# Fourteen stores per batch row of an attention stage move from ScalarE's DMA queue to SyncE's

## The chip, the cores and the metric

The kernel runs on one core of a Trainium2 chip. The metric is the device time of one execution in microseconds (us), lower is better; a figure is the median of several runs.

## The reference

The input x has 16 batch rows of 512 tokens with 128 features. It is layer-normalised to xn, and the output is x + attention(xn) + ffn(xn). The attention has 16 heads of width 8 and relative positions clipped at 20 both ways:

```python
q, k, v = proj(Wq, bq), proj(Wk, bk), proj(Wv, bv)      # (B, 16, 512, 8)
idx = jnp.clip(pos[None, :] - pos[:, None], -20, 20) + 20
attn1 = jnp.einsum('bhqd,bhkd->bhqk', q, k)
attn2 = jnp.einsum('bhqd,qkd->bhqk', q, rel_k[idx])
attn = jax.nn.softmax((attn1 + attn2) / scale, axis=-1)
x = einsum('bhqk,bhkd->bhqd', attn, v) + einsum('bhqk,qkd->bhqd', attn, rel_v[idx])
out = x.transpose(0, 2, 1, 3).reshape(B, S, E) @ Wo.T + bo
```

The ffn half is a second attention with 4 heads (shared keys and values of width 32) and a mixture of 8 experts, top 2, with a shared expert.

## The kernel before

Three stages run one after the other: `attend` (the attention above), `mix` (the second attention) and `experts`. The change touches `attend` alone, which ends near 1480 us of the execution.

`attend` works on batch rows b = 0 to 15. A row is cut into 16 units (`u`), 4 for each tile `t = u // 4` of 128 queries; a unit holds four (32 queries x 4 heads) blocks of scores. In a unit, TensorE computes the scores of a pair of blocks (L455), VectorE adds the relative window and takes the negated maximum (L631, L666), ScalarE takes the exponential with the row sum (L834) into one of four buffers `probs[u % 4]`, and TensorE transposes these in the next unit (L467), ScalarE (L808) and VectorE (L648) copying the transposes out of three PSUM banks that all such jobs use in turn (`b_pt`, `JOBS`). Attended values are accumulated three units later (L489).

The relative part goes through scratch memory in HBM. SyncE (SP), which computes nothing, issues in program order:

- after each unit, the store of a band of the probabilities (L376, two DMAs, semaphores `p_out`); ScalarE may write that buffer again, four units later, only after they landed
- at u = 1, 5, 9, 13, `read_features`: it waits for the four units' stores of the tile to land (L299) and reads the band back skewed (`left` L305, `feat` L311, four DMAs each); GpSimd (POOL) folds it (L936 to L945), TensorE transposes it at the next u that is a multiple of 4 (L502)
- at u = 2, 6, 10, 14, `load_win`: four DMAs (L293) of the query-times-relative-key products `scr["qr"]`, two tiles ahead
- spread over u = 3 to 12 (`SPREAD`, 18 DMAs, L275), the next row's split queries and keys from `scr["parts"]`; at u = 4 its `left_of` (L283)

The next but one row (`n = b + LEAD`, `LEAD = 2`) is prepared in the same loop (`prep` on every engine). For that row ScalarE copies the products with the relative keys from PSUM at u = 10, 11, 14, 15 (`read_qr`: L724 into `QR0`, L725 into `QR[t % 2]`, two buffers for four tiles t = 0 to 3), and the bf16 parts of q and k (`high`, `middle`). In the kernel before, ScalarE's own queue issues the stores of these: `store_qr` (L731, 320 KB each) at u = 11, 12, 15 and at u = 0 of the next row, `store_parts` (L744, three of 128 KB) at u = 10 and u = 15, and `store_first` (L739, four of 8 KB) at u = 1. The lowest parts, made on GpSimd, are stored by SP in `prep_rest` (L331). SP also loads X of the next prepared row at u = 12 (L253) and stores the finished y (L365, u = 11).

Rows -2 and -1 (`lead`) only prepare rows 0 and 1. SP does row -2's `prep`, then `prep_rest(0)`, the first loads of `left_of`, window and all 18 of q and k, a few margins, `load_win(0, 1)`, and only then enters `rows(sp, row)`, of which row -1 is the first.

`read_qr` guards its buffer with a semaphore for each of the two:

```python
need(act, out_qr[t % 2], n, 8 * NT, 16 * (t // 2))   # t = 2 waits for the store of t = 0 alone
```

Of the kernel before, what the change touches and what calls it, by code (L numbers as in the profile page):

```python
# [21 lines left out]
B, S, E = 16, 512, 128  # L22
NT = S // P
H, HD = 16, 8
MAX_REL = 20
QBLK = 32
NQB = P // QBLK
# [20 lines left out]
NJ = 4  # L48
# [24 lines left out]
LEAD = 2  # L73
# [42 lines left out]
def attend(nc, w, scr):  # L116
# [11 lines left out]
    with ExitStack() as ctx:  # L128
# [6 lines left out]
        def sem(name):  # L135
            return ctx.enter_context(nc.semaphore("a_s_" + name))
# [42 lines left out]
        QR0 = sb("qr_first", [P, NT, H])  # L179
# [27 lines left out]
            "stats_ok", "mv_ok", "rstd_add", "rstd_ok", "x_less", "xn_ok"))  # L207
        hi_ok, rest_ok, mid_ok, lo_ok = ([sem(f"{n}{c}") for c in range(3)] for n in ("hi_ok", "rest_ok", "mid_ok", "lo_ok"))
        t2_ok = sem("t2_ok")
        out_xn, out_sp, out_0 = sem("out_xn"), sem("out_sp"), sem("out_0")  # L210
        out_qr = [sem(f"out_qr{k}") for k in range(2)]
        bo_ok = sem("bo_ok")

        def need(eng, sm, b, per_row, c):

            value = b * per_row + c
            if not (isinstance(value, int) and value <= 0):
                eng.wait_ge(sm, value)
# [9 lines left out]
        def job_read(eng, b, job):  # L228

            need(eng, pt_ev[bank_of(job)], jobs_before(b, job, bank_of(job)), 1, 1)  # L230
# [17 lines left out]
        def _(sp):  # L248
# [3 lines left out]
            def load_x(n):  # L252
                sp.dma_start(X[:], w["x"][n].rearrange("(t p) e -> p t e", p=P)).then_inc(x_in, 16)  # L253
# [61 lines left out]
            def prep(b, u):  # L315

                n = b + LEAD
                if n >= B:
                    return
                if u == 4:  # L320
                    sp.wait_ge(xn_ok, n + 1)
                    sp.dma_start(scr["xn"][n], X[:]).then_inc(out_xn, 16)
                if u == 12 and n + 1 < B:
                    job_done(sp, b, (3, "xt", 0))
                    sp.wait_ge(out_xn, 16 * n + 16)
                    load_x(n + 1)

            def prep_rest(n):
                for k in range(3):
                    sp.wait_ge(lo_ok[k], n + 1)  # L330
                    sp.dma_start(scr["parts"][n, k, 2], SP[k][2][:]).then_inc(out_sp, 16)  # L331

            def row(b, s, m, first=False, tail=False, lead=False):
                last = isinstance(b, int) and b == B - 1
                for u in range(12 if tail else UNITS):
# [4 lines left out]

                    if not tail and u % 4 == 2 and not (last and t >= NT - 2):
                        if t == 1 and not last:
                            for k in range(2):
                                sp.wait_ge(out_qr[k], 8 * NT * (b + 2))
                                sp.sem_inc(room, 1)
                        load_win(b + (t >= NT - 2), (t + 2) % NT)
                    if u % 4 == 1 and not (first if u == 1 else tail):
                        read_features(b, u)
# [34 lines left out]
            for u in range(UNITS):  # L383
                prep(-LEAD, u)
            prep_rest(0)
            for k in range(2):
                sp.wait_ge(out_qr[k], 8 * NT)
            sp.wait_ge(out_0, 16 * NQB)
            sp.wait_ge(out_sp, PART_STORES)
            load_left(0, 0)  # L390
# [321 lines left out]
        def _(act):  # L712
# [3 lines left out]
            def read_qr(b, u, t):  # L716
                n = b + LEAD
                for hf in range(2):
                    job = (u, "qr", hf)
                    bank = b_pt[bank_of(job)][:, 0, 0:G * FAR].rearrange("p (h r) -> p h r", r=FAR)  # L720
                    job_done(act, b, job)
                    need(act, out_qr[t % 2], n, 8 * NT, 16 * (t // 2))
                    need(act, out_0, n, 16 * NQB, 0)
                    nc.scalar.activation(QR0[:, t, hf::2], bank[:, :, 0], ACT.Copy)  # L724
                    nc.scalar.activation(QR[t % 2][:, hf::2, :], bank, ACT.Copy).then_inc(pt_ev[bank_of(job)], 1)  # L725

            def store_qr(b, t):
                n, u = b + LEAD, (10, 11, 14, 15)[t]
                for hf in range(2):
                    job_read(act, b, (u, "qr", hf))  # L730
                act.dma_start(scr["qr"][n * NT + t], QR[t % 2][:].rearrange("p h r -> p (h r)")).then_inc(out_qr[t % 2], 16)  # L731

            def store_first(b):
                n = b + LEAD
                for hf in range(2):
                    job_read(act, b, (15, "qr", hf))
                for i in range(NQB):
                    rows_of = QR0[i * QBLK:(i + 1) * QBLK].rearrange("p t (g h) -> p (t g) h", h=NJ)
                    act.dma_start(scr["qr0"][n, :, :, i], rows_of).then_inc(out_0, 16)  # L739

            def store_parts(n, c, done):
                for k in range(3):
                    act.wait_ge(done[k], n + 1)
                    act.dma_start(scr["parts"][n, k, c], SP[k][c][:]).then_inc(out_sp, 16)  # L744

            def high(n, k):
                need(act, out_sp, n, PART_STORES, 0)
# [5 lines left out]

            def prep(b, u):
                n = b + LEAD
                if -LEAD < b < B - 1 and u == 0:
                    store_qr(b - 1, NT - 1)
                if -LEAD < b < B - 1 and u == 1:
                    store_first(b - 1)
                if n >= B:  # L760
                    return
                if u in (11, 12, 15):
                    store_qr(b, (11, 12, 15).index(u))
                if u == 10:
                    store_parts(n, 0, hi_ok)
                if u == 15:
                    store_parts(n, 1, mid_ok)
                if u == 3:
                    job = (3, "xt", 0)
                    job_done(act, b, job)  # L770
# [1019 lines left out]
```

## Time and profile before

| what | value |
|---|---|
| median of 3 runs | 2381.51 us (2380.97 to 2386.8) |
| the profiled execution, its time | 2381.51 us |
| its span, first to last instruction | 2379.7 us |
| busy: TensorE, VectorE, ScalarE, GpSimd | 2097.2, 1854.2, 1591.6, 1030.8 us |
| ScalarE's DMA queue (q10) | 56832 packets, 34.09 MB |
| SP's DMA queue (q1) | 514102 packets, 190.53 MB |

Times in the profile are microseconds from the span's start, unless marked ns. DVE is VectorE, ACT ScalarE, PE TensorE's matmuls, PEld its weight loads, POOL GpSimd. A q behind an engine's name (SPq, ACTq) is its instruction queue, where DMAs are issued. In brackets stands the idle time ahead of an instruction and what ended it; "issue" is idle time with no releaser in the profile. The DMA share is the mean busy share of the 16 DMA engines.

### The profile page before, as it was taken

To read this page: it belongs to the slowest core of one execution; us is meant where nothing else is said; L and a number is where in the kernel's file an instruction comes from. 1 tells how busy PE (TensorE), PEld (TensorE's weight loads), DVE (VectorE), ACT (ScalarE), POOL (GpSimd) and SP (SyncE) were. 2 spreads that over 40 slices of the span, in tenths; PEclk is the share of its full clock that TensorE was granted. 3 is DMA by queue.
4 is the path that set the end of the run, shared out by engine and by line. 5 is a ranking of instruction groups with operands and counts; after the bars stand their busy time and mean duration, and the time that the engine had idled before them with its cause. 6 is when DMAs were issued, how large, how long until landed. Compare 5 with 4: busy or idle time off the path is not lost. (4 is left out here: it accounts for less than half of the span.)

```text
span 2379.7 us, 77272 instructions
## 1 busy us (share of the span) xinstructions
PE 2097.2 (88%) x27816; PEld 1436.8 (60%) x27816; DVE 1854.2 (78%) x4151; ACT 1591.6 (67%) x4178; POOL 1030.8 (43%) x1270
## 2 busy tenths in 40 slices
PE   3498898889888899889898887699999969999999
PEld 1366666666666666666666665366666636665665
DVE  1388889889988988988988986477676647777777
ACT  2387888888888888888888875477777642232222
POOL 3346656656665665665666553010010013333331
PEclk7699999999999999999999998699999979999999
DMA  3355655656665665665665543000100020100100
GB/s 115 97 126 136 158 141 136 155 150 134 149 151 143 137 151 137 140 159 135 135 159 145 119 107 60 27 28 27 35 31 26 26 72 27 31 26 26 38 28 18
DMA packets 571232, 228.63 MB, mean 96 GB/s; under 512 B 465590, under 2 KB 543030, under 8 KB 566326
## 3 DMA queue, kind: packets, MB, share of 16 engines
q1 hardware_dynamic: 514102, 190.53, 33.7%
q10 hardware_dynamic: 56832, 34.09, 4.8%
q8 instruction: 191, 3.13, 0.6%
q14 instruction: 107, 0.88, 0.1%
HBM read 129.61 MB, written 94.90 MB: 94 GB/s over the span
## 5 line engine op out<-in xcount | busy, mean ns | idle before, releaser
L834 ACT ACTIVATE a_probs<-a_bank_s,a_neg_max 128x512 f32<-128x512 f32 x1024 | 698.2, 694 | 140.2 <-DVE a_neg_max L666 138.2
L666 DVE TENSOR_REDUCE a_neg_max<-a_bank_s 128x2 f32<-128x1024 f32 x512 | 627.0, 1225 | 55.3 <-ACT a_probs L834 0.9
L467 PE MATMUL a_bank_pt<-a_ident,a_probs 128*128 128x128 f32 x4096 | 589.1, 283 | 69.5 <-ACT a_feat_t L849 38.8
L467 PEld LDWEIGHTS a_bank_pt<-a_ident,a_probs 128*128 128x128 f32 x4096 | 439.4, 142 | 204.7 <-issue 93.3
L808 ACT ACTIVATE a_probs_t<-a_bank_pt 128x512 f32<-128x512 f32 x512 | 311.6, 609 | 95.8 <-PE a_bank_pt L467 77.8
L648 DVE COPY a_probs_t<-a_bank_pt 128x512 f32<-128x512 f32 x512 | 350.3, 684 | 17.1 <-PE a_bank_pt L467 7.2
L489 PE MATMUL a_bank_o<-a_probs_t,a_v 128*32 128x128 f32 x8192 | 277.9, 276 | 1.7 <-DVE a_probs_t L648 0.3
L1557 ACT ACTIVATE e_gate<-e_bank_g 128x512 f32<-128x512 f32 x144 | 85.9, 597 | 274.9 <-PE e_bank_g L1496 274.9
L489 PEld LDWEIGHTS a_bank_o<-a_probs_t,a_v 128*32 128x32 f32 x8192 | 209.7, 110 | 55.3 <-issue 50.5
L631 DVE TENSOR_TENSOR a_bank_s<-a_bank_s,a_win 128x144 f32<-128x144 f32 (+2 forms) x640 | 161.2, 271 | 99.0 <-PE a_bank_s L455 95.8
L956 POOL TENSOR_TENSOR a_win<-a_raw,a_band 128x1152 f32<-128x1152 f32 x64 | 168.7, 2637 | 159.8 <-issue 81.4
L834 ACT ACTIVATION_READ_ACCUMULATOR a_probs<-a_bank_s,a_neg_max 128x1 f32 x1024 | 215.8, 211 | 0.0
L455 PE MATMUL a_bank_s<-a_kl,a_q 48*32 48x204 bf16 (+14 forms) x3840 | 154.6, 271 | 66.9 <-ACT a_probs L834 42.4
L1504 PEld LDWEIGHTS e_bank_y<-e_w,e_hid 128*128 128x128 f32 x1152 | 149.4, 192 | 95.2 <-issue 56.5
L1246 DVE TENSOR_REDUCE m_neg_max<-m_bank_s 128x2 f32<-128x1024 f32 x128 | 156.7, 1225 | 61.6 <-PE m_bank_s L1210 54.4
L1343 ACT ACTIVATE m_probs<-m_bank_s,m_neg_max 128x512 f32<-128x512 f32 x256 | 173.4, 682 | 13.4 <-DVE m_neg_max L1246 5.2
L1309 POOL TENSOR_TENSOR m_rms<-m_rms,m_pows 128x4 f32<-128x4 f32 x16 | 16.1, 1008 | 370.2 <-DVE m_rms L1259 370.2
L1219 PEld LDWEIGHTS m_bank_pt<-m_ident,m_probs 128*128 128x128 f32 x1024 | 112.5, 143 | 99.7 <-issue 83.4
L455 PEld LDWEIGHTS a_bank_s<-a_kl,a_q 48*32 48x32 bf16 x3840 | 59.9, 89 | 185.3 <-issue 171.8
L1504 PE MATMUL e_bank_y<-e_w,e_hid 128*128 128x128 f32 x1152 | 156.0, 279 | 16.1 <-DVE e_hid L1666 16.1
L936 POOL TENSOR_TENSOR a_left<-a_left,a_keep 128x512 f32<-128x512 f32 x64 | 81.6, 1275 | 204.0 <-DMA a_left<-scr_probs 203.9
L455 PE MATMUL a_bank_s<-a_k,a_q 48*32 48x512 bf16 (+15 forms) x4096 | 166.0, 289 | 0.0
(167 smaller groups left out, 3552.2 us busy)
## 6 DMA issues: line engine op xcount, KB each, us to landing
scr_probs<-a_probs SPq DMA_DIRECT2D x512, 72.0 KB, 3.0
a_raw<-scr_qr SPq DMA_DIRECT2D x256, 96.0 KB
scr_qr<-a_qr ACTq DMA_DIRECT2D x64, 320.0 KB, 4.1
a_feat<-scr_probs SPq DMA_DIRECT2D x256, 78.0 KB, 2.6
a_left<-scr_probs SPq DMA_DIRECT2D x256, 64.0 KB, 2.4
scr_parts<-a_sp ACTq DMA_DIRECT2D x96, 128.0 KB
scr_parts<-a_sp SPq DMA_DIRECT2D x48, 128.0 KB
a_q<-scr_parts SPq DMA_DIRECT2D x32, 192.0 KB
```

The lines of the kernel that those rows point to most:

```text
L455: ins = nc.tensor.matmul(b_s[g * QBLK:(g + 1) * QBLK, p, a:z], Q[s][par:par + ROWS, half, at:at + QBLK], keys[s][par:par + ROWS, half, a:z ...
L467: ins = nc.tensor.transpose(b_pt[bank_of(job)][:, 0, t * P:(t + 1) * P], probs[(u - 1) % 4][:, j, MAX_REL + t * P:MAX_REL + (t + 1) * P], ...
L489: ins = nc.tensor.matmul(out, V[s][:, V_SLOTS.index((edge, kt)), j, hh * 24:hh * 24 + 32], blocks[:, :, :, kt * P + j * QBLK:kt * P + (j + ...
L631: ins = nc.vector.tensor_tensor(near, near, bass.AP(own.tensor, own.offset, [own.ap[0], [step, n], [1, z - a]]), ALU.add)
L648: nc.vector.tensor_copy(probs_t[(u - 1) // 2 % 2][:, spot(u - 1, PLACES[j]), :], b_pt[bank_of(job)][:, 0, :]).then_inc(pt_ev[bank_of(job)], 1)
L666: nc.vector.tensor_reduce(neg_max[:, 2 * pair:2 * pair + 2], b_s[:, 2 * pair:2 * pair + 2, :], AX.X, ALU.max, negate=True).then_inc(max_ok, 1)
L808: nc.scalar.activation(probs_t[(u - 1) // 2 % 2][:, spot(u - 1, PLACES[j]), :], b_pt[bank_of(job)][:, 0, :], ACT.Copy).then_inc(pt_ev[bank ...
L834: nc.scalar.activation(probs[u % 4][:, j, MAX_REL:MAX_REL + S], b_s[:, j, :], ACT.Exp, bias=neg_max[:, j:j + 1], accum_out=sums[:, t, PLAC ...
L956: nc.gpsimd.tensor_tensor(win[t % 2][:], over, band[:].rearrange("p (o h c) -> p o h c", o=1, h=1) .to_broadcast([P, NQB, NJ, WIN]), ALU.m ...
L1246: nc.vector.tensor_reduce(neg_max[:, 2 * pair:2 * pair + 2], b_s[:, 2 * pair:2 * pair + 2, :], AX.X, ALU.max, negate=True).then_inc(max_ok, 1)
L1343: nc.scalar.activation(probs[:, j, :], b_s[:, j, :], ACT.Exp, bias=neg_max[:, j:j + 1], accum_out=sums[s][:, u, j:j + 1]).then_inc(exp_ok, 1)
L1504: ins = nc.tensor.matmul(b_y[k][:, t * P:(t + 1) * P], hid[k][:, t * P:(t + 1) * P], w2[:, e, :], start=True, stop=True)
```

## The change

All fourteen stores of a prepared row that ScalarE's queue issued are issued by SP instead, and the two `out_qr` semaphores become one.

- `store_parts` for the high parts is at SP's u = 11 (was ScalarE's u = 10), for the middle parts at u = 15. `store_qr` of tiles 0, 1, 2 stays at u = 11, 12, 15; at u = 12 it stands behind the load of X. Tile 3's and the four of `store_first` go to `prep_rest`, at u = 1 behind `read_features`.
- In the two lead rows these stores are part of SP's `prep` too, so those of prepared row 1 come in SP's order behind the first loads and `load_win(0, 1)`.
- `read_qr` of tiles 2 and 3 waits until the stores of tiles 0 and 1 have both landed.

```diff
-        out_qr = [sem(f"out_qr{k}") for k in range(2)]
+        out_xn, out_sp, out_qr, out_0 = sem("out_xn"), sem("out_sp"), sem("out_qr"), sem("out_0")
@@ SP, prep
+                if u == 11:
+                    for k in range(3):
+                        sp.wait_ge(hi_ok[k], n + 1)
+                        sp.dma_start(scr["parts"][n, k, 0], SP[k][0][:]).then_inc(out_sp, 16)
                 if u == 12 and n + 1 < B:
                     job_done(sp, b, (3, "xt", 0))
                     sp.wait_ge(out_xn, 16 * n + 16)
                     load_x(n + 1)
+                if u in (11, 12, 15):
+                    store_qr(b, (11, 12, 15).index(u))
+                if u == 15:
+                    for k in range(3):
+                        sp.wait_ge(mid_ok[k], n + 1)
+                        sp.dma_start(scr["parts"][n, k, 1], SP[k][1][:]).then_inc(out_sp, 16)
+            def store_qr(b, t):
+                n, u = b + LEAD, (10, 11, 14, 15)[t]
+                for hf in range(2):
+                    job_read(sp, b, (u, "qr", hf))
+                sp.dma_start(scr["qr"][n * NT + t], QR[t % 2][:].rearrange("p h r -> p (h r)")).then_inc(out_qr, 16)
             def prep_rest(n):
+                store_qr(n - LEAD, NT - 1)
+                for i in range(NQB):
+                    rows_of = QR0[i * QBLK:(i + 1) * QBLK].rearrange("p t (g h) -> p (t g) h", h=NJ)
+                    sp.dma_start(scr["qr0"][n, :, :, i], rows_of).then_inc(out_0, 16)
@@ SP, row
                         if t == 1 and not last:
-                            for k in range(2):
-                                sp.wait_ge(out_qr[k], 8 * NT * (b + 2))
-                                sp.sem_inc(room, 1)
+                            sp.wait_ge(out_qr, 16 * NT * (b + 2))
@@ ScalarE, read_qr
-                    need(act, out_qr[t % 2], n, 8 * NT, 16 * (t // 2))
+                    need(act, out_qr, n, 16 * NT, 16 * 2 * (t // 2))
@@ ScalarE
-            def store_qr(b, t):
...
-            def store_first(b):
...
-            def store_parts(n, c, done):
...
@@ ScalarE, prep
-                if -LEAD < b < B - 1 and u == 0:
-                    store_qr(b - 1, NT - 1)
-                if -LEAD < b < B - 1 and u == 1:
-                    store_first(b - 1)
-                if u in (11, 12, 15):
-                    store_qr(b, (11, 12, 15).index(u))
-                if u == 10:
-                    store_parts(n, 0, hi_ok)
-                if u == 15:
-                    store_parts(n, 1, mid_ok)
```

## Rows read from the trace of the kernel before

**Rows 1.** Stretches of a steady row: busy time (instructions) per engine, clock, DMA share, GB/s.
```profile
1041.20:1127.40 86.20, 76.26 (x1359) 55.40 (x1357) 76.30 (x161) 71.98 (x190) 52.32 (x74) 1.00 0.59 142
...
876.00:882.00 6.00, 5.43 (x91) 4.32 (x90) 5.76 (x21) 4.19 (x12) 5.62 (x7) 1.00 0.73 153
882.00:888.00 6.00, 4.53 (x95) 3.05 (x93) 5.66 (x12) 4.43 (x13) 5.61 (x14) 1.00 1.20 125
```

**Rows 2.** Whom ScalarE waited for, 60 to 1420 us: total, times, longest.
```profile
ACT a_probs_t L808 <- issue: 16.8, 12, 1.6
ACT a_qr_first L724 <- PE a_bank_pt L467: 9.2, 13, 1.0
```

**Rows 3.** Timeline of ScalarE and its queue in one row: start, us, instruction.
```profile
957.63 0.18 ACT L724 ACTIVATE a_qr_first<-a_bank_pt 128x8 f32<-128x8 f32 x1 [0.89 <-PE a_bank_pt L467]
...
968.86 1.38 ACTq L739 DMA_DIRECT2D scr_qr<-a_qr_first  x2
970.34 0.60 ACT L808 ACTIVATE a_probs_t<-a_bank_pt 128x512 f32<-128x512 f32 x1 [1.41 <-issue]
```

**Rows 4.** Timeline of VectorE over the same two places.
```profile
958.88 0.69 DVE L648 COPY a_probs_t<-a_bank_pt 128x512 f32<-128x512 f32 x1 [0.23 <-PE a_bank_pt L467]
...
973.78 1.22 DVE L666 TENSOR_REDUCE a_neg_max<-a_bank_s 128x2 f32<-128x1024 f32 x1 [0.46 <-ACT a_probs L834]
```

**Rows 5.** What SP's queue waited for, 179 to 1300 us, 13 rows.
```profile
SPq L299 <- DMA scr_probs<-a_probs: 112.0, 30, 7.0
SPq L376 <- ACT a_probs L834: 62.3, 75, 3.3
```

**Rows 6.** Timeline of SP's queue around u = 11 to 13 of one row.
```profile
854.02 1.02 SPq L253 DMA_DIRECT2D a_x<-in_x  x1
855.08 3.63 SPq L275 DMA_DIRECT2D a_kl<-scr_parts  x1
...
862.83 2.02 SPq L305 DMA_DIRECT2D a_left<-scr_probs  x4
```

**Rows 7.** X's load, its landing, and ScalarE's first read at u = 14, two rows of thirteen.
```profile
L253 SPq DMA_DIRECT2D a_x<-in_x x1: 405/405/405, 339.6 to 339.6; - x1
...
DMA to landing us min/median/max: 9.1/9.1/9.1
...
348.55 0.18 ACT L724 ACTIVATE a_qr_first<-a_bank_pt 128x8 f32<-128x8 f32 x1
...
L253 SPq DMA_DIRECT2D a_x<-in_x x1: 403/403/403, 508.2 to 508.2; - x1
...
DMA to landing us min/median/max: 10.6/10.6/10.6
...
521.29 0.17 ACT L724 ACTIVATE a_qr_first<-a_bank_pt 128x8 f32<-128x8 f32 x1
```

**Rows 8.** The DMA queue of ScalarE: packets, MB, share of 16 engines' span.
```profile
q10 hardware_dynamic: 56832, 34.09, 4.8%
```

**Rows 9.** Timeline of the start, SP's queue, ScalarE and VectorE.
```profile
90.32 1.74 SPq L293 DMA_DIRECT2D a_raw<-scr_qr  x4
...
94.42 0.40 SPq L253 DMA_DIRECT2D a_x<-in_x  x1
...
64.03 0.18 ACT L724 ACTIVATE a_qr_first<-a_bank_pt 128x8 f32<-128x8 f32 x1 [1.58 <-PE a_bank_pt L437]
...
67.17 0.18 ACT L724 ACTIVATE a_qr_first<-a_bank_pt 128x8 f32<-128x8 f32 x1 [1.73 <-PE a_bank_pt L437]
...
92.70 0.69 ACT L834 ACTIVATE a_probs<-a_bank_s,a_neg_max 128x512 f32<-128x512 f32 x1 [24.63 <-DVE a_neg_max L666]
...
97.75 0.87 DVE L588 BATCH_NORM_STATS2 a_stats<-a_x 128x6 f32<-128x128 f32 x4 [3.69 <-DMA a_x<-in_x]
```

**Rows 10.** A tile's folded features ready on GpSimd, and their transposes on TensorE.
```profile
824.23 0.22 POOL L945 TENSOR_TENSOR a_feat<-a_left 128x16 f32<-128x16 f32 x1
...
829.76 0.60 PE L502 MATMUL a_bank_pt<-a_ident,a_feat 128*128 128x128 f32 x4
```

More of the change, by code:

```diff
@@ L209, in attend @@
         t2_ok = sem("t2_ok")
-        out_xn, out_sp, out_0 = sem("out_xn"), sem("out_sp"), sem("out_0")
-        out_qr = [sem(f"out_qr{k}") for k in range(2)]
+        out_xn, out_sp, out_qr, out_0 = sem("out_xn"), sem("out_sp"), sem("out_qr"), sem("out_0")
         bo_ok = sem("bo_ok")
@@ L385, in _ @@
             prep_rest(0)
-            for k in range(2):
-                sp.wait_ge(out_qr[k], 8 * NT)
+            sp.wait_ge(out_qr, 16 * NT)
             sp.wait_ge(out_0, 16 * NQB)
@@ L725, in read_qr @@
                     nc.scalar.activation(QR[t % 2][:, hf::2, :], bank, ACT.Copy).then_inc(pt_ev[bank_of(job)], 1)
-            def store_qr(b, t):
[L728 to L731, printed above, removed]
-            def store_first(b):
[L734 to L739, printed above, removed]
-            def store_parts(n, c, done):
-                for k in range(3):
-                    act.wait_ge(done[k], n + 1)
-                    act.dma_start(scr["parts"][n, k, c], SP[k][c][:]).then_inc(out_sp, 16)
             def high(n, k):
```

## The prediction

> **What bounds the kernel.** I read the busy shares of a steady row first, then the waits of ScalarE, the timelines of ScalarE, VectorE and SP's queue, the landings of single DMAs, and the start. In a steady row of 86.2 us VectorE is busy 76.3 us, TensorE 76.3, ScalarE 72.0 [rows 1]: none is full, and the row is a loop of scores, maximum and exponential in which an interruption of any of the three can last. At the turn of a row, where VectorE has its normalisation statistics and sums besides, it is nearly full: 5.76 and 5.66 of 6.00 us [rows 1]. So a stall of ScalarE there is worth only what it leaves VectorE idle. DMA engines are busy 0.59 on average, but SP's queue has little left: it waits some 13.4 us of a row (112.0 and 62.3 us over 13 rows) [rows 5] and otherwise issues.
>
> **What leaves ScalarE.** Fourteen DMA issues per row. Most lie under activations already handed over. Those that do not are the four small stores and the four stores of u = 15: ScalarE sat idle 16.8 us ahead of L808 and 9.2 us ahead of L724 (there the profile names TensorE, yet the idle starts when the queue begins its DMAs) [rows 2], for instance 1.41 us and 0.89 us in one row [rows 3]. That is 26.0 us, 1.9 us for each of 14 rows. VectorE shows how much of it counts: 0.46 us idle behind the first, 0.23 us behind the second [rows 4]; a neighbouring row shows half of that. I take 0.5 us a row, 14 rows, **-7 us**; bounds -4 and, if everything came through, -26.
>
> **What SP gets.** Fourteen issues at 0.4 to 0.7 us (X's load takes 0.40 us, four `left` loads 2.02, two small stores 1.38) [rows 3, 6, 7]: about 7 us a row against its 13.4 us of waits. Over a whole row it fits, but the places matter, since all waits behind the new ones come later: band stores (and so ScalarE's reuse of the buffer four units later), `read_features`, the window loads.
> - At u = 1, eight issues go ahead of the band store, the window load and the q and k loads: some 4 us of delay, and the waits of u = 3 to 5 give back a part. Queued behind is `read_features` of u = 5, for which GpSimd waits, then TensorE. Its result is ready at 824.45 and used at 829.76: 5.3 us of room [rows 10]. Cost 0. If SP were still the whole 7 us behind: 1.7 us a row.
> - At u = 15, four issues, 2 us; the tile read at u = 1 has a similar room. Cost 0.
> - At u = 11 and 12, five issues go into SP's fullest place. X's load takes 9.1 to 10.6 us to land there [rows 7], the k load issued behind it keeps SP busy for 3.63 us, and the next `read_features` starts only at 862.83 [rows 6]. SP's work is backed up in the DMA engines.
>
> **The added wait.** The store of tile 1 now stands behind X's load, and `read_qr` of tile 2 waits for it; before it waited only for tile 0's. Behind that wait on ScalarE stand the copy of the next transposes and the exponentials, so TensorE and VectorE follow within a microsecond, and there (u = 14) none of them is full. When does that store land? Where X lands now, plus what the newly queued 704 KB ahead (three high parts, tile 0) takes. The price: ScalarE's queue took 4.8% of 2379.7 us, 114.2 us, 7.1 us a row [rows 8]. The four small stores cost the step of the DMA share from 0.73 to 1.20 over 6 us, 2.8 us [rows 1]. The other 4.3 us are 2048 KB, so 704 KB take 1.5 us. X lands at 348.7 and is followed by the read at 348.55 in one row; 518.8 and 521.29 in another [rows 7]. Over the thirteen rows (these are near the ends) the room runs from -0.7 to 2.5 us, mean 1.2. With 1.5 us more, the excess over the room averages 0.6 us: times 14, **+8 us**. Lower bound: only the high parts count as new (0.8 us), 0.3 a row, +4. Upper: the 1.9 us of SP's added issue time come on top (3.4 us), 2.2 a row, +31. I take the 1.5, as the engines are already backed up when SP reaches them, so issue time hides.
>
> By the Trainium skill, "DMA: Bandwidth & Descriptors", section "Queues, rings and completion order", each DMA engine takes the descriptors of one queue in order and goes round robin between queues; the trace agrees as far as it goes, since X on SP's queue lands 9.1 to 10.6 us after its issue. The sum above needs only the landings.
>
> **The start.** For prepared row 1, SP issues the stores only when it enters `rows`, behind the first loads: after 90.32 us [rows 9]. Before, ScalarE issued them while the first loads ran, and made its last reads of that row at 64.03 and 67.17 us [rows 9]. Now `read_qr` of tile 2 cannot run until tiles 0 and 1 are stored. The first loads come 1.5 us later (three low-part stores now behind the small ones) and end up to 3.6 us sooner, since nine stores (1728 KB at the price above) no longer share the engines: 88.2 instead of 90.3. Then 1.7 us for the window load and seven issues, 3.5 us: 93.5; landing as X's load there, 94.42 to 97.75, 3.3 us [rows 9]: 96.8. From this read to that of tile 3 it is 3.1 us (64.03 to 67.17), 99.9; the last products are ready 0.5 us before, and from there to the first exponential the 2.4 us that now lie between 90.32 and 92.70: 101.8 instead of 92.70, +9.1 us. Given back: VectorE's 3.69 us wait for X [rows 9], which will have landed. **+5.5 us.** Bounds: +2 (a landing at 2 us and the copies overlapping), +12 (nothing given back, the DMAs queueing for 3 us).
>
> **Sum**, from the profiled execution's own 2381.51 us, which is also the median: 2381.5 - 7 + 8 + 5.5 = **2388.0 us**. Nothing changes after `attend`.
>
> **Rivals.**
> - *R1, the backlog costs the full 3.4 us.* For: the k load that already blocks SP for 3.63 us. Against: issue time under a backlog hides. -7 + 31 + 5.5: 2411 us.
> - *R2, features late.* SP stays 7 us behind until u = 5; TensorE waits 1.7 us each row: -7 + 8 + 24 + 5.5: 2412 us. Against: 13.4 us of waits a row.
> - *R3, faster: the whole stall of ScalarE comes through.* The place is u = 1 and u = 15; 26 us less, the read at u = 14 never waits (0), the start +5.5: 2361 us. It decides once more than 13 us of the 26 come through and the store of tile 1 lands within the present room of 1.2 us. Against: VectorE full there [rows 1, 4].
> - *R4, the queue makes no difference.* Both queues feed the same engines, so the store of tile 1 lands as now, and the start's wait hides: -4 + 4 + 2, about 2383 us. Beside it stands the Trainium skill, "DMA: Bandwidth & Descriptors", section "Issuing engines are not separate DMA queues": DMAs of all issuing engines end on the same 16 engines and interleave, and spreading them saves only the issuer's time. Against R4: that says nothing of a program order, and program order is what the start hangs on.
>
> **How the numbers follow.** Forecast 0.55 (own range 2381 to 2397), R1 0.13, R2 0.07, R3 0.10, R4 0.15. A measurement tells about 0.3% (7.1 us) from no change, 2374.4 to 2388.6. Faster: R3 and a little of R4, 0.12. Same: most of R4 and half the forecast, 0.41. Slower: the other half, R1, R2, 0.47. The range leaves out R3 and half the upper cases' tails: 2376 to 2412.
>
> **What would show it.** ScalarE without idle at u = 1 and 15, VectorE's gaps of 0.46 and 0.23 us gone. Idle time ahead of L724 at u = 14, released by the store of `scr_qr`, 0 to 2 us. In the start, L724 near 97 us instead of 64, the first L834 near 102. GpSimd's waits for `left` longer than before, without TensorE's L502 waiting more. Wrong would be: no wait at u = 14 (R3, R4), more than 2 us there (R1), L502 waiting for GpSimd in each row (R2), or a first exponential at 93 us.

## The result and the profile after

The changed kernel takes **2439.61 us** (median of 4 runs, 2433.53 to 2444.78) against 2381.68 us (4 runs, 2380.97 to 2386.8) for the kernel before in the same session: 1.0233 times as long, 95% interval 1.0206 to 1.026. It is slower, by 58 us, above the range of the prediction. The profiled execution took 2443.62 us, its span is 2441.8 us, 62.1 us longer than that of before.

Where the 62.1 us lie is read from one instruction that runs once a row: ScalarE's copy of the attended values of a row's last head group (L840 before, L827 after; a line number is always that of the kernel in question). First the row of before, then of after: duration min/median/max in ns, first and last start.

```profile
L840 ACT ACTIVATE a_o_sb<-a_bank_o x16: 592/626/629, 198.8 to 1472.7; 128x512 f32<-128x512 f32 x16
```

```profile
L827 ACT ACTIVATE a_o_sb<-a_bank_o x16: 591/594/597, 203.7 to 1535.0; 128x512 f32<-128x512 f32 x16
```

The start costs 4.9 us (198.8 to 203.7). The 15 rows from the first to the last copy go from 84.93 to 88.75 us each, 3.83 us a row, 57.4 us in all; the last of the 15 intervals is 70.9 us in both. Behind the last copy both kernels take the same time (907.0 and 906.8 us). So most of the loss is spread over the steady rows.

The same 15 rows as windows, before and after (length, then busy time and instructions of PE, PEld, DVE, ACT, POOL, clock, DMA share, GB/s):

```profile
198.80:1472.70 1273.90, 1138.29 (x20260) 832.72 (x20260) 1136.33 (x2368) 1067.67 (x2802) 764.67 (x1053) 1.00 0.59 139
```

```profile
203.70:1535.00 1331.30, 1163.62 (x20260) 849.93 (x20260) 1134.67 (x2368) 1069.91 (x2802) 764.17 (x1052) 0.97 0.56 133
```

VectorE, ScalarE and GpSimd have no more to do than before, and the DMA engines' share falls from 0.59 to 0.56. TensorE, with the same 20260 matmuls, is busy 25.3 us longer at a mean granted clock of 0.97 instead of 1.00; this comes back below. The rest is waiting. For whom ScalarE waits, 60 to 1480 us (it answers to [rows 2]):

```profile
ACT a_probs L821 <- DVE a_neg_max L682: 132.9, 290, 1.7
ACT a_qr_first L740 <- issue: 78.9, 15, 33.9
ACT a_probs_t L795 <- PE a_bank_pt L483: 77.8, 117, 2.4
ACT a_probs L821 <- issue: 5.8, 4, 2.0
ACT a_probs L821 <- DMA scr_probs<-a_probs: 3.4, 2, 2.1
```

Two things are seen here. ScalarE's idle time of 16.8 us ahead of the copy of the transposes is gone, as forecast. And ahead of L740, the read at u = 14, it waits 78.9 us: 33.9 us once, in the start, and 45.0 us in 14 rows, 3.2 us each, up to 6.0. One such row on SP's queue, ScalarE, TensorE and VectorE:

```profile
887.71 0.89 SPq L393 DMA_DIRECT2D scr_probs<-a_probs  x2
888.65 1.57 SPq L325 DMA_DIRECT2D scr_parts<-a_sp  x3
890.33 0.40 SPq L341 DMA_DIRECT2D scr_qr<-a_qr  x1
890.77 1.50 SPq L274 DMA_DIRECT2D a_kl<-scr_parts  x2
892.32 0.42 SPq L382 DMA_DIRECT2D scr_y<-a_y_in  x1
892.78 1.11 SPq L393 DMA_DIRECT2D scr_probs<-a_probs  x2
893.99 0.41 SPq L252 DMA_DIRECT2D a_x<-in_x  x1
894.50 3.19 SPq L341 DMA_DIRECT2D scr_qr<-a_qr  x1
897.74 0.33 SPq L274 DMA_DIRECT2D a_kl<-scr_parts  x1
898.21 0.91 SPq L393 DMA_DIRECT2D scr_probs<-a_probs  x2
902.12 1.93 SPq L304 DMA_DIRECT2D a_left<-scr_probs  x4
...
903.40 0.18 ACT L740 ACTIVATE a_qr_first<-a_bank_pt 128x8 f32<-128x8 f32 x1 [4.10 <-issue]
...
903.96 1.12 PE L483 MATMUL a_bank_pt<-a_ident,a_probs 128*128 128x128 f32 x4 [4.36 <-ACT a_qr L741]
...
905.12 0.69 DVE L664 COPY a_probs_t<-a_bank_pt 128x512 f32<-128x512 f32 x1 [4.38 <-PE a_bank_pt L483]
```

The store of tile 1 (894.50) takes 3.19 us to issue behind X's load and lands 8.8 us after its issue began, at 903.3; the read follows at 903.40, and TensorE and VectorE stand still as long as ScalarE. But SP is late before that store. Here X's load is issued 5.3 us before ScalarE is ready to read (893.99 to 899.3). In the row of [rows 6] it was issued at 854.02, and this line is the read:

```profile
865.32 0.18 ACT L724 ACTIVATE a_qr_first<-a_bank_pt 128x8 f32<-128x8 f32 x1
```

That is 11.3 us. So in this row SP's queue is 6 us later against ScalarE. Over thirteen rows the lead of X's load over the moment at which ScalarE is ready to read is 11.4 us on average before and 6.7 us after, 4.8 us less. Tile 1's store lands 0.8 us behind X in each of them.

The stall has an echo in TensorE's clock. In the row above:

```profile
895.60:902.40 6.80, 3.56 (x59) 2.27 (x48) 4.25 (x8) 3.38 (x9) 0.55 (x3) 1.00 0.45 143
902.50:909.30 6.80, 5.34 (x60) 3.82 (x60) 2.18 (x4) 3.96 (x12) 3.02 (x5) 0.50 0.67 117
```

TensorE stood idle for 4.36 us up to 903.96, and from 902.5 to 909.3 us it is granted 0.50, the lower of its two levels (1.2 instead of 2.4 GHz). A stretch of 3.4 or 6.8 us at the lower level comes with the stall in 13 of the 14 rows that have one; in the kernel before the clock is at 1.00 from 184.9 to 1389.8 us. TensorE's 25.3 us of added busy time, 1.7 us a row, go with these stretches, 71.7 us in all over the 15 rows. No run takes this part away by itself, so how much of the 3.8 us a row it makes is open.

For whom SP waits, over thirteen rows (184 to 1338 us, answering to [rows 5]):

```profile
SPq L298 <- DMA scr_probs<-a_probs: 102.1, 30, 5.8
SPq L393 <- ACT a_probs L821: 46.6, 76, 3.1
SPq L341 <- ACT a_v_in L785: 14.5, 10, 2.9
```

SP got 5 us of issues a row more, but the two waits of [rows 5] went only from 174.3 to 148.7 us, 2.0 us a row. The first of them, the landing of SP's own band stores, hardly moved: 112.0 to 102.1. And the third line is new: a store of `QR` that stands in SP's order makes SP wait until ScalarE has filled the buffer. With the smaller ones at L341 these new waits are 19.5 us, 1.5 us a row. After its issue a band store lands no later than before (median 2.6 us against 3.0), nor does a `left` load (2.4 in both): they are issued later.

The start went as the prediction laid it out (to be set beside [rows 9]; the 5.25 us of two merged stores contain a wait):

```profile
86.64 1.75 SPq L292 DMA_DIRECT2D a_raw<-scr_qr  x4
...
91.39 5.25 SPq L341 DMA_DIRECT2D scr_qr<-a_qr  x2
...
95.05 0.18 ACT L740 ACTIVATE a_qr_first<-a_bank_pt 128x8 f32<-128x8 f32 x1 [33.93 <-issue]
...
97.83 0.18 ACT L740 ACTIVATE a_qr_first<-a_bank_pt 128x8 f32<-128x8 f32 x1 [1.07 <-PE a_bank_pt L453]
...
100.45 0.69 ACT L821 ACTIVATE a_probs<-a_bank_s,a_neg_max 128x512 f32<-128x512 f32 x1 [1.72 <-DVE a_neg_max L682]
```

### The profile page after: what moved, and what is told of

The parts are those of the page before. It is cut to its first block and busy times, and to the rows that moved or that the text cites. A ratio compares the mean times of both kernels' runs of the same rounds, so it can differ in the third digit from the quotient of the medians.

```text
span 2441.8 us, 77225 instructions
## 1 busy us (share of the span) xinstructions
PE 2122.4 (87%) x27816; PEld 1453.6 (60%) x27816; DVE 1852.5 (76%) x4151; ACT 1594.5 (65%) x4178; POOL 1030.8 (42%) x1270
## 5 line engine op out<-in xcount | busy, mean ns | idle before, releaser
L483 PE MATMUL a_bank_pt<-a_ident,a_probs 128*128 128x128 f32 x4096 | 597.3, 286 | 103.5 <-ACT a_qr L741 49.0
L483 PEld LDWEIGHTS a_bank_pt<-a_ident,a_probs 128*128 128x128 f32 x4096 | 449.3, 144 | 237.1 <-issue 94.4
L505 PE MATMUL a_bank_o<-a_probs_t,a_v 128*32 128x128 f32 x8192 | 286.9, 282 | 1.8 <-DVE a_probs_t L664 0.3
L505 PEld LDWEIGHTS a_bank_o<-a_probs_t,a_v 128*32 128x32 f32 x8192 | 215.5, 112 | 58.1 <-issue 49.4
L1330 ACT ACTIVATE m_probs<-m_bank_s,m_neg_max 128x512 f32<-128x512 f32 x256 | 173.3, 682 | 13.4 <-DVE m_neg_max L1233 5.2
```

The source lines that it names most:

```text
L483: ins = nc.tensor.transpose(b_pt[bank_of(job)][:, 0, t * P:(t + 1) * P], probs[(u - 1) % 4][:, j, MAX_REL + t * P:MAX_REL + (t + 1) * P], ...
L505: ins = nc.tensor.matmul(out, V[s][:, V_SLOTS.index((edge, kt)), j, hh * 24:hh * 24 + 32], blocks[:, :, :, kt * P + j * QBLK:kt * P + (j + ...
L1330: nc.scalar.activation(probs[:, j, :], b_s[:, j, :], ACT.Exp, bias=neg_max[:, j:j + 1], accum_out=sums[s][:, u, j:j + 1]).then_inc(exp_ok, 1)
```

## The experiments

Two theories at first. **A**: the added wait at u = 14 costs the time. **B**: SP's queue is the bound once the fourteen issues are in it, and the wait is only where this shows. Each ratio is to the kernel before, run on the same chip, with its 95% interval. For each kernel I also took the row (first to last copy as above, over 15), the issue time of SP per row (the durations of its DMA instructions between these two copies, each taken by itself, over 15; a merged row of the timeline, as x6, would count the waits between its issues too), what is left of the row (SP rest), and TensorE's mean granted clock between the copies. A part of the issue time is itself blocked time: an issue that stands behind a backlog takes longer.

| kernel | us | ratio | row | SP issues | SP rest | clock |
|---|---|---|---|---|---|---|
| before | 2381.7 to 2384.4 | 1 | 84.93 | 64.62 | 20.30 | 0.999 |
| after | 2439.61 | 1.0233 | 88.75 | 69.79 | 18.96 | 0.973 |
| e1 after, two semaphores | 2436.39 | 1.0240 | 88.25 | 69.65 | 18.60 | 0.974 |
| e2 before, one semaphore | 2381.52 | 1.0007 | 84.75 | 64.26 | 20.48 | 1.000 |
| e4 before, 5 stores on SP | 2398.33 | 1.0097 | 85.96 | 67.66 | 18.30 | 0.995 |
| e9 before, 9 stores on SP | 2428.84 | 1.0188 | 88.63 | 69.85 | 18.78 | 0.977 |
| e5 before, 14 tiny issues | 2393.42 | 1.0062 | 85.07 | 66.99 | 18.08 | 0.997 |
| e10 before, 14 copies on SP | 2506.3 | 1.0513 | 93.15 | 74.25 | 18.89 | 0.958 |
| e11 the copies on ScalarE | 2569.76 | 1.0791 | 96.07 | 65.03 | 31.04 | 0.932 |
| e6 after, reads behind the store | 2468.58 | 1.0375 | 90.17 | 74.32 | 15.86 | 0.963 |
| e7 before, reads behind the store | 2441.33 | 1.0245 | 87.91 | 70.52 | 17.38 | 0.981 |
| e8 after, start on ScalarE | 2430.18 | 1.0203 | 87.99 | 68.82 | 19.17 | 0.977 |
| e12 e1, small stores on ScalarE | 2413.25 | 1.0107 | 87.28 | 69.16 | 18.11 | 0.984 |
| e13 before, small stores split | 2379.75 | 0.9989 | 84.71 | 63.98 | 20.73 | 0.999 |
| e15 before, 3 off SP | 2384.84 | 1.0003 | 84.83 | 62.47 | 22.36 | 0.999 |
| e16 before, 7 off SP | 2391.06 | 1.0024 | 84.93 | 59.30 | 25.63 | 0.999 |
| e17 before, the 3 on ScalarE | 2392.37 | 1.0038 | 85.01 | 63.52 | 21.50 | 0.999 |
| e18 after, 3 off SP | 2423.07 | 1.0159 | 87.47 | 68.57 | 18.90 | 0.979 |
| e19 after, 7 off SP | 2419.71 | 1.0131 | 86.81 | 65.66 | 21.15 | 0.984 |
| e20 e19, two semaphores | 2417.71 | 1.0136 | 86.95 | 66.77 | 20.18 | 0.983 |

Where the row gets longer by 1 us or more, the clock falls with it, and TensorE's busy time rises: 75.9 us a row before, 77.6 after, 77.3 in e9, 81.0 in e11.

**e1 and e2: the semaphore apart from the queue.** e1 is the changed kernel with a semaphore for each buffer again; e2 is the kernel before with one.

```diff
-                    need(act, out_qr, n, 16 * NT, 16 * 2 * (t // 2))
+                    need(act, out_qr[t % 2], n, 8 * NT, 16 * (t // 2))
```

> The changed kernel with the two buffer semaphores back: the read of tile 2 waits for tile 0's store alone; all fourteen stores stay on SP. Theory A (the added wait is the loss: each row idles ScalarE 1.8 to 6.0 us ahead of the read at u = 14): tile 0's store landed 4.9 us after its issue, 4 us before the read, so the idle goes; a row comes back from 90.4 to 86.4 us or a little less, 2381.5 + 3 (start) - 7 = 2378 to 2388 us. Theory B (SP's queue has become the bound, some wait or other must pass its lateness on): the idle moves to another wait on a DMA (band stores ahead of L821, features ahead of L518, tile 1's store ahead of the read at u = 15) and the time stays at 2425 us or above.

> The kernel before with one semaphore for both buffers, all stores still on ScalarE's queue: the added wait alone. Tile 1's store is issued at 852.8 and lands 7.9 us later, 4.6 us before the read at 865.32. Both theories expect 2381.5 within 3 us; if the wait alone costs, it would be up to 2400 us.

e1: 2436.39 us (2430.06 to 2439.17), 1.0240 [1.0219, 1.026]; e2: 2381.52 us, 1.0007 [0.9995, 1.0018]. Theory A falls. e1 no longer waits at L744 in any steady row, yet is as slow as the changed kernel. ScalarE now stops for its probability buffers, and TensorE for the features:

```profile
ACT a_qr_first L744 <- issue: 31.4, 1, 31.4
ACT a_probs L825 <- DMA scr_probs<-a_probs: 16.6, 11, 2.2
ACT a_probs L825 <- issue: 14.1, 11, 2.4
...
PE a_bank_pt L522 <- POOL a_feat L936: 17.3, 16, 2.1
```

The band stores and the features depend on DMAs that stand in SP's queue; for the 14.1 us the profile names no releaser. The 45 us at u = 14 were one face of its lateness.

**e4 and e9: part of the move alone.** The kernel before, with tile 3's store and the four small ones on SP at u = 1 (e4), and with tile 2's and the three middle parts at u = 15 besides (e9). Both semaphores stay.

```diff
@@ e4, SP
             def prep_rest(n):
+                store_last(n - LEAD)      # tile 3 and the four of store_first
@@ e9, SP, prep
+                if u == 15:
+                    store_15(b)           # tile 2 and the three middle parts
```

> The kernel before with only the store of tile 3 and the four small stores moved to SP's u = 1; the others and both semaphores as before. It measures the gain on ScalarE (its 1.4 us idle behind the small stores is gone) against SP's lateness from u = 1 on. Theory A: SP has room, 2381.5 - 5 = 2375 to 2380 us. Theory B: five issues of 3.2 us in all on a full queue, some of it comes through: 2385 to 2400 us. The start should be later by less than 1 us in either.

> The kernel before with the nine stores of u = 15 and u = 1 on SP; the three high parts and tiles 0 and 1 (u = 10 to 12) stay on ScalarE, two semaphores. With the last five alone it was 2398.3 us. If every issue on SP costs in proportion (theory B), nine of fourteen give 2381.7 + 9/14 x 55 = 2417 us, 2405 to 2425. If the backlog at u = 11 and 12 is where the loss arises, it stays near 2398 to 2403 us.

e4: 2398.33 us, 1.0097 [1.0066, 1.0128]. e9: 2428.84 us (2427.64 to 2430.74), 1.0188 [1.0171, 1.0205]. Five issues cost 17 us, nine 46 (4 us above the forecast range), fourteen 58. In e9 nothing was moved to u = 11 and 12, and X's load has nothing new around it; the prediction gave these nine no cost at all. What waits in e9:

```profile
ACT a_probs L841 <- DMA scr_probs<-a_probs: 28.9, 18, 2.6
ACT a_probs L841 <- issue: 13.9, 12, 2.3
...
PE a_bank_pt L523 <- POOL a_feat L952: 36.6, 29, 3.0
```

**e5: issues without data.** Fourteen DMAs of 4 bytes a row at the places of the stores, which stay on ScalarE.

```diff
+            def tiny(n, first, count):
+                for k in range(first, first + count):
+                    sp.dma_start(scr["tiny"][n, k:k + 1, 0:1], ident[0:1, 0:1]).then_inc(tiny_out, 16)
```

> The kernel before with fourteen added DMAs of 4 bytes per row on SP at the places of the moved stores (four at u = 11, one at u = 12 behind X's load, four at u = 15, five at u = 1); nothing is moved. Adds SP's issue time, some 6 us a row, and no data. Theory A: no added wait on ScalarE, so 2381.5 within 4 us. Theory B: if SP's issue time is what counts, its lateness shows in waits for band stores or features: 2395 to 2440 us.

2393.42 us (2386.11 to 2404.36), 1.0062 [1.0036, 1.0088], between the two forecasts. A tiny one takes 253 ns at the median, but the one behind X's load up to 4.5 us; the fourteen take 5.6 us of a row. The `a_kl` loads, one of which stood behind X's load before, take 3.3 us less. So SP's issue time rose by 2.4 us a row: the blocked time passes to whichever issue comes next. Fourteen issues with hardly any data cost 12 us, a fifth of the loss.

```profile
L318 SPq DMA_DIRECT2D scr_tiny<-a_ident x209: 238/253/4523, 93.5 to 1322.5; - x105
```

**e10 and e11: full-size copies on one queue or the other.** The kernel before with fourteen additional stores of the same sizes, on SP (e10) or on ScalarE (e11). Both move the same additional data. Theory C in the forecasts is the thought that the bytes in SP's queue, ahead of band stores and loads, count and not the time of the issues.

```diff
+                    sp.dma_start(scr["big"][n, k], wide).then_inc(tiny_out, 16)     # e10
+                    act.dma_start(scr["big"][n, k], wide).then_inc(tiny_out, 16)    # e11
```

> The kernel before with fourteen added DMAs per row on SP, at the places of the moved stores, now of the moved stores' full sizes and shapes (from a constant tile to spare memory); ScalarE's own fourteen stay. It differs from the run with fourteen DMAs of 4 bytes (2393.4 us) in the bytes alone. Theory C (what counts is the moved bytes in SP's queue, ahead of the band stores and feature loads, not the time of the issues): 2425 to 2450 us, the loss of the change again. If the issue time counts: 2390 to 2405 us.

> The same fourteen full-size copies per row, but issued from ScalarE's queue beside its own. The same bytes on the same DMA engines in total. Theory C (it is the queue): ScalarE's stalls behind issues double, some 5 to 15 us, 2387 to 2400 us, and SP's landings hardly move. If the load of the DMA engines as such counts, whatever the queue: 2425 us or more, as with the copies on SP.

e10: 2506.3 us, 1.0513 [1.049, 1.0536], far above both forecasts; e11: 2569.76 us, 1.0791 [1.0764, 1.0818], above 2387 to 2400 and in the range that was laid down for the load of the DMA engines as such (2425 us or more). e10 and e5 differ in the bytes alone and lose 123 and 12 us, so bytes count; in e10 they also stand in SP's issue time (9.6 us a row more), while its rest is 18.9 us as in the other kernels with added issues. In e11 SP is not late (it rests 31.0 us a row); ScalarE's idle time now stands around its own DMAs:

```profile
ACT a_qr_first L728 <- issue: 83.3, 28, 6.9
...
ACT a_probs_t L835 <- issue: 68.8, 14, 5.7
```

So a doubled set of stores hurts on either queue, and more on the one that also computes. How much of either loss is the added load of the DMA engines (share 0.61 in both, 0.59 before) these two runs do not separate. That the stores cost so little on ScalarE before is no rule for twice as many.

**e6 and e7: what the place of a blocking wait is worth.** `read_features`, which waits for landings, issued behind the unit's band store instead of ahead of it; e6 in the changed kernel, e7 in the kernel before.

```diff
-                    if u % 4 == 1 and not (first if u == 1 else tail):
-                        read_features(b, u)
@@ behind the band store
+                    if u % 4 == 1 and not (first and u == 1):
+                        read_features(b, u)
```

> The changed kernel with SP's read_features moved behind the band store of its unit (u = 1, 5, 9, 13), so that SP does not stand at the wait for the landing of the tile's last stores while other issues are ready. Theory B (SP's row is full: about 73 us of issues and 13 us of waits that are landings of its own stores, so no slack): taking the landing waits out from between gives SP back some 3 to 8 us a row, and the row falls from 88.8 us towards 85: 2385 to 2415 us. Theory A (the wait of the read at u = 14 and the backlog behind the loads are the loss, not SP's program): the store of tile 1 stays behind the same loads, 2430 to 2440 us. Features later than their use would show as waits of L518 and make it slower than 2440 us.

> The kernel before with the same reordering of read_features and nothing else. In the kernel before SP's lateness reaches the engines only in single waits (7.3 us of L502 in all), so both theories expect little: 2376 to 2383 us; if the features come too late for their use, 2390 us or more.

e6: 2468.58 us, 1.0375 [1.0341, 1.0409]; e7: 2441.33 us (2423.6 to 2446.16), 1.0245 [1.0224, 1.0266]. Both came out in the case set down for features that come too late; I had not expected that of e7 by either theory. SP rests less there (17.4 us a row), but its issue time rises by 5.9 us a row without one issue added (the `left` loads take 15.2 instead of 9.4 us), and TensorE's wait for the features rises from 7.3 to 51.0 us:

```profile
PE a_bank_pt L504 <- POOL a_feat L947: 51.0, 25, 3.9
```

The landing waits of [rows 5] are thus also the place at which features are timely: time that SP spends there isn't time that it has.

**e8: the start alone.** The changed kernel, with prepared row 1's stores issued by ScalarE as before, except the last five.

```diff
+                if isinstance(b, int) and b == -1:
+                    if u in (11, 12, 15):
+                        store_qr(b, (11, 12, 15).index(u))
```

> The changed kernel, but prepared row 1 (the lead row behind the first loads) keeps its nine stores before the start on ScalarE. The start alone: the first exponential was at 100.45 us after the change and at 92.70 before; the end of the first row's attention moved by 4.9 us (198.8 to 203.7). Expected 3 to 6 us below the changed kernel: 2433 to 2437 us, first exponential near 91 to 93 us. If the start were most of the loss, far lower.

2430.18 us, 1.0203 [1.0181, 1.0225], 9.4 us under the changed kernel and 3 us under the range; the first exponential is at 92.60 us, and the first copy L846 at 196.9 us instead of 203.7, so 6.8 us of it are the start.

**e12 and e13: the four small stores.** e12 is e1 with these four back on ScalarE. e13 is the kernel before with two of them at u = 1 and two at u = 2.

```diff
-                if -LEAD < b < B - 1 and u == 1:
-                    store_first(b - 1)
+                if -LEAD < b < B - 1 and u in (1, 2):
+                    store_first(b - 1, u - 1)
```

> The changed kernel with two semaphores, and the four small stores (512 packets of 16 bytes each) left on ScalarE; ten large ones on SP. With two semaphores and all fourteen it was 2436.4 us. Theory C with bytes or packets in SP's queue: the small ones cost 2.8 us of the engines against 4.3 us for the ten large, so a third or more of the 55 us comes back: 2410 to 2422 us. If the large ones alone make the loss: 2430 to 2438 us.

> The kernel before with the four small stores on ScalarE in two halves, two behind u = 1 and two behind u = 2, against four behind u = 1. ScalarE's idle time behind them (16.8 us in 12 places) should fall to near 0; VectorE showed 0.1 to 0.46 us a row of it, so 2381.7 - 1.5 to - 6 = 2376 to 2380 us. If the loads behind them come later and matter: 2383 us or more.

e12: 2413.25 us (2396.59 to 2419.48), 1.0107 [1.007, 1.0144]: the four of 8 KB are worth 23 us of e1's 55 at the medians, more than their share of the issues (e12's runs lie 23 us apart). On SP one takes 632 ns to issue, a store of 320 KB 407 ns:

```profile
L341 SPq DMA_DIRECT2D scr_qr<-a_qr x64: 319/407/4157, 28.8 to 1375.8; - x64
...
L347 SPq DMA_DIRECT2D scr_qr<-a_qr_first x64: 627/632/1862, 38.9 to 1378.5; - x64
```

e13: 2379.75 us (12 runs), 0.9989 [0.9977, 1.0001]. ScalarE's idle time ahead of L808 is all but gone (0.3 us), and the kernel gains 3 us at the median, 5 at most by the interval. So ScalarE's stall at u = 1 was worth no more than that.

**e15, e16, e17: is SP the bound before the change?** SP relieved in the kernel before: the three low-part stores issued by GpSimd (e15), four of five `left_of` loads of a row too (e16), the three stores by ScalarE instead (e17).

```diff
@@ e15, e16: SP                               @@ and GpSimd
-                    sp.dma_start(scr["parts"][n, k, 2], SP[k][2][:]).then_inc(out_sp, 16)
+                        nc.gpsimd.dma_start(scr["parts"][n, k, 2], SP[k][2][:]).then_inc(out_lo, 16)
@@ e16: SP, u = 4
-                        load_left(b + 1, 1 - s)
@@ GpSimd
+                    if t == 1 and not last:
+                        load_left(b + 1, 1 - s)
@@ e17: ScalarE
+                if -LEAD < b < B - 1 and u == 2:
+                    store_parts(b + 1, 2, lo_ok)
```

> The kernel before, with the three lo-part stores of a row issued by GpSimd instead of SyncE. Theory B (the row is SyncE's issue time plus its landing waits): three issues fewer give about 0.6 us each, 1.7 us a row, 15 rows: 2355 to 2375 us. Rival C (a loop of the exps, the scores and VectorE sets the row before, SyncE has just room): 2378 to 2383 us. Rival D (GpSimd's issues delay its window copies and features): over 2388 us, with PE's wait for a_feat well over 7 us.

> As the last, and four of the five loads of left_of issued by GpSimd too: seven issues a row fewer on SyncE. Theory B: 7 times 0.6 = 4.2 us a row, 15 rows: about 2320 to 2350 us, unless VectorE or PE is the next bound, and in any case under the last kernel's time. Rival C: 2378 to 2383 us. Rival D: slower than the last kernel, over 2390 us.

> The kernel before, with the three lo-part stores of a row issued by ScalarE at head 2 instead of SyncE. Theory B: as with GpSimd on SyncE's side, less what ScalarE stalls for three more issues (0.3 to 1.1 us a row): 2362 to 2380 us. Rival C: ScalarE's exps are the row, so 3 issues there cost 3 times 0.2 to 0.6 us a row: 2385 to 2405 us.

e15: 2384.84 us, 1.0003 [0.9992, 1.0015]; e16: 2391.06 us, 1.0024 [1.0007, 1.004]; e17: 2392.37 us, 1.0038 [1.0021, 1.0055]. Rival C holds for the kernel before, and theory B as I had put it falls: seven issues fewer leave the row at 84.93 us, and SP rests 25.6 us instead of 20.3. Before, the row is not set by SP, which keeps just up; that the loop of scores, maximum and exponential sets it is what remains, and was not tried by itself. e16's number lies in rival D's range, but not by D's cause: TensorE waits 4.8 us for the features (7.3 before), and the excess is behind the rows: at the entry of `mix` the load of `m_xn` is waited for 15.8 us; the second row is that of before.

```profile
ACT m_square L1367 <- DMA m_xn<-scr_xn: 15.8, 1, 15.8
```

```profile
ACT m_square L1351 <- DMA m_xn<-scr_xn: 9.2, 1, 9.2
```

**e18, e19, e20: the same relief in the changed kernel.** The edits of e15 and e16 applied to it, all fourteen stores still on SP; e20 is e19 with e1's two semaphores.

> The changed kernel, with the three lo-part stores of a row issued by GpSimd instead of SyncE. If SyncE's queue is the bound of the changed kernel: three issues fewer at 0.4 to 0.65 us each, 15 rows, give 18 to 29 us: 2410 to 2422 us. If it is the order of SyncE's queue and the added wait alone, whatever its load: 2432 to 2445 us.

> As the last, and four of the five loads of left_of issued by GpSimd too (seven issues a row fewer on SyncE). If SyncE's queue is the bound: 2387 to 2408 us, the start's 5 to 9 us and some of the added wait left over. If it is the order and the added wait alone: 2430 to 2445 us.

> The last kernel with one semaphore for each of the two QR buffers. If the added wait is still worth something once SyncE is relieved: 10 to 25 us under the last kernel. If it was only another face of SyncE's lateness: within 5 us of it.

e18: 2423.07 us (2421.42 to 2424.99), 1.0159 [1.0142, 1.0176]; e19: 2419.71 us, 1.0131 [1.0102, 1.0159]; e20: 2417.71 us, 1.0136 [1.0112, 1.0159]. The edits that gave nothing before give 17 and 20 us here, so it is the move that made SP a bound. Both gave less than I had expected (18 to 29, and 32 to 52 us); e20's change of 2 us is within its forecast. In `attend`, e19 is 34.8 us shorter than the changed kernel (last copy at 1500.2 instead of 1535.0) and gives a part back at the entry of `mix`. And with seven issues off, SP's issue time is 65.7 us a row, 1.0 above that of before, and its rest 21.2 us, yet the row is 1.9 us longer. So the total alone does not tell whether SP is late. TensorE's busy time is 0.96 us a row above that of before, at a mean clock of 0.984. The second semaphore changes nothing in e20: without the wait at the read, the score matmuls are late instead. VectorE's wait for them in e20, against 44.1 us in 66 waits in the kernel before (200 to 1500 us):

```profile
DVE a_bank_s L653 <- PE a_bank_s L477: 71.7, 66, 3.3
```

The relief of e18 to e20 is at u = 1 and u = 4; five of the new issues stand at u = 11 and 12, before a band store that is waited for, and stay. That this place costs the remaining 28 us of the rows, the slower clock behind its stalls included, is my reading. I did not run the kernel that takes those five alone away.

## Why the prediction was wrong

Taken by its own steps:

- **What leaves ScalarE, -7.** The idle time at u = 1 went away. e13 takes the larger part of it away with nothing else and gains 0 to 5 us (interval), 3 at the median. The size was right, or somewhat high.
- **What SP gets, cost 0. This step failed.** It set about 7 us of issues against "its 13.4 us of waits" and said "over a whole row it fits". Fourteen issues added 5.2 us of issue time, and the row grew by 3.8. In every kernel with issues added at SP and the reads in their old place, SP's rest fell from 20.3 us a row by 1.1 to 2.2 us and stayed there, between 18.1 and 19.2, while its issue time went from 64.6 up to 74.3. The larger part of the 13.4 us are waits for landings of SP's own stores: they begin when SP has issued and last as long as a landing lasts, 8.3 us of a row before and 8.0 to 9.5 in these kernels. When SP comes later, they come later. Only the 62.3 us at L376, where SP waits for ScalarE, were room, and they did shrink (to 46.6); but the moved stores brought 19.5 us of waits for their own data with them, a term that the step put at nothing. SP had thus no room for the added issues with 64.6 us of issue time in a row of 84.93.
- **u = 1 and u = 15, cost 0.** e4 measures five of these issues at 17 us, e9 all nine at 46 us. The 5.3 us of room of one tile [rows 10] were real: TensorE's wait for features in the changed kernel is 3.2 us in all. But the room of one tile was spent by a delay that is not made up before the next.
- **The added wait, +8 (0.6 us a row).** The mechanism is in the trace: the store of tile 1 lands behind X and is waited for. It is 3.2 us a row, five times the forecast, and above the upper bound of 2.2. The step added 1.5 us to X's landing (tile 1's store lands 0.8 us behind X) and took X's issue as fixed against ScalarE; X's load was 4.8 us later against it on average. It is also not a cost of its own: e1 removes the wait and keeps the time, e2 adds it and costs nothing.
- **TensorE's clock.** It stood at 1.00 in [rows 1], and the sum has no term for it. In the changed kernel it falls to 0.50 for 3.4 or 6.8 us with 13 of 14 stalls, and TensorE is busy 1.7 us a row longer. R1 and R2 counted stalls without this echo too.
- **The start, +5.5.** First exponential forecast at 101.8, read at 100.45; the read of tile 2 at 96.8, read at 95.05; cost 4.9 us in the profiles, 6.8 by e8. Right.
- **The rivals.** R1's sign (more than 2 us of wait at u = 14) appeared, and its 2411 us was the nearest but one and still 29 us low: it priced the backlog at one place. R2's sign did not appear in the changed kernel, only once the wait was gone (e1, e9). Both named SP's lateness, and both took it as a sum paid once a row at one spot. R4 and R3 are out; the Trainium skill's rule beside R4, that DMAs of all issuing engines end on the same 16 engines and spreading them saves only the issuer's time ("DMA: Bandwidth & Descriptors", section "Issuing engines are not separate DMA queues"), agrees with the traces: the DMA share over the 15 rows is 0.59 before and 0.56 after, and what changed was when SP issued.

By place the loss is 57.4 us in the rows (ScalarE's gain already taken off) and 4.9 us in the start, together 62.3 us, the difference of the two profiles but for 0.2 us. That says where it lies; a sum by causes does not come out of these runs.

What is shown: the move, not the semaphore, costs the time; SP kept just up before and is late after; relieving it gives back a third. What stays open: the remaining 1.9 us a row of e19 and e20, how much of it belongs to u = 11 and 12, how much of every loss is the slower clock behind the stalls, and how issue time and bytes share in SP's lateness (e5, e10). No kernel run here is measurably faster than the kernel before.

## What to carry to other kernels

In this kernel an in-order queue's waits were room only where they were for another engine; waits for landings of its own transfers moved with it and counted as busy time. Before adding issues to such a queue, take its landing waits off the room, add the waits that the moved DMAs bring along, and look at the places: here SP had no room left with 64.6 us of issues in a row of 84.9, 76%. A stall that repeats can also cost more than its length, by the clock of the engine that it stops. And whether a queue bounds must be tried in both directions: taking issues away gave nothing here, adding any cost something at once.

## What was not expected of the hardware

- The time that SP needs to issue a DMA depends on what is in front of it, more than on the DMA: a store of 320 KB took 0.32 to 4.16 us (median 0.407), one of 4 bytes 0.24 to 4.5 us (median 0.253); in the row shown the store of 320 KB behind X's load took 3.19 us.
- Issue time so blocked is not additive: fourteen tiny issues took 5.6 us of a row and raised SP's issue time by 2.4, as the `a_kl` loads behind them took 3.3 us less.
- Stalls of TensorE of 2.1 to 6.3 us once a row came with its granted clock falling to 0.50 for 3.4 or 6.8 us, and 20260 matmuls were busy 1163.6 instead of 1138.3 us.
- A store of 8 KB in many small packets took longer to issue (632 ns) than one of 320 KB (407 ns), and four of them were worth 23 us over the kernel.
